# A block's result leaves PSUM through ScalarE instead of VectorE in the first layer

## What was changed

ScalarE's `block_out`, used until now in the second layer only, is called in both layers, ahead of `block_in` and `block_gelu` in a tick. VectorE's `block_out` and its calls are gone.

```diff
@@ scalar
             def blocks_tick(l, tick, expert=None):
-                if l == 1 and (b := block_at(tick, DOWN + 1)) is not None:
+                if (b := block_at(tick, DOWN + 1)) is not None:
                     block_out(l, b)
                 if (b := block_at(tick, 0)) is not None and b % 2 == 0:
                     block_in(l, b)
@@ vector
-            def block_out(l, b):
-                at = l * BLOCKS + b
-                e.wait_ge(s_l2, at + 1)
-                if at >= RR:
-                    e.wait_ge(s_sent[b % RR], 16 * (at // RR))
-                e.tensor_copy(res[:, b % RR, :], po[:, 0:D]).then_inc(s_res, 1)
-
-            def blocks_tick(l, tick):
-                if (b := block_at(tick, DOWN + 1)) is not None:
-                    block_out(l, b)
-
@@ vector, scan_group
-                    if (tick := tick_at(g, n)) is not None:
-                        blocks_tick(0, tick)
...
-                    for tick in range(CLOSE, BLOCKS + DRAIN):
-                        blocks_tick(0, tick)
```

## The program it belongs to

```python
# first layer, mixer: a selective scan with 16 states per channel
A_bar = jnp.exp(delta[..., None] * A)
Bx = (delta * x)[..., None] * B_sel[:, :, None, :]
_, all_h = lax.associative_scan(_assoc_op, (A_bar, Bx), axis=1)
y = jnp.sum(C_sel[:, :, None, :] * all_h, axis=-1)
...
# first layer, experts
h = jnp.einsum('td,ndh->tnh', xt, w1) + b1
h = jax.nn.gelu(h, approximate=False)
out_all = jnp.einsum('tnh,nhd->tnd', h, w2) + b2
sel = jnp.take_along_axis(out_all, top_i[:, :, None], axis=1)
out = (sel * top_w[:, :, None]).sum(axis=1)
...
x = x + attn(xn) + ffn(xn)
```

## Baseline

| | before |
|---|---|
| median of 3 runs | 825.48 us |
| the profiled execution: its own time / its span | 829.28 us / 827.5 us |
| busy of the span: TensorE, VectorE, ScalarE, GpSimd | 606.2, 675.0, 511.0, 471.5 us |
| VectorE scan, 128x512 (L1382) | 1213 ns each |
| ScalarE gelu of the first layer, 128x512 (L705) | 599 ns each, 72 times |
| ScalarE gelu of the second layer, 128x128 (L702) | 388 ns each |
| ScalarE decay, 128x510 (L683) | 708 ns each, 128 times |
| ScalarE copy of `px`, 128x512 (L691) | 598 ns each |

### Its profile

One profiled execution on the slowest core, in us unless ns is written; L12 is line 12 of the kernel. 1 busy time (PEld: TensorE's weight loads), 2 busy tenths in 40 slices (PEclk: granted clock), 3 DMA queues, 4 the chain that ended last, 5 costly groups with the idle time before them and its releaser, 6 DMA issues.

```text
span 827.5 us, 16485 instructions
## 1 busy us (share of the span) xinstructions
PE 606.2 (73%) x4572; PEld 455.6 (55%) x4572; DVE 675.0 (82%) x1215; ACT 511.0 (62%) x1133; POOL 471.5 (57%) x488
## 2 busy tenths in 40 slices
PE   3661176678988989898998486748888878888850
PEld 2440032256656666575676486737767667767640
DVE  6998989998988888788887999588876966877916
ACT  2684599186766868485644456638676475565634
POOL 2321478658687878688786313053665655656630
PEclk9785579999999999999999567558898999999985
DMA  8413234554554444544446703011111111111119
GB/s 230 145 40 130 56 96 106 121 134 126 131 122 126 128 122 121 136 114 130 118 115 177 199 19 90 1 35 27 38 35 35 42 33 39 38 40 36 38 55 266
DMA packets 69075, 78.40 MB, mean 95 GB/s; under 512 B 10880, under 2 KB 44006, under 8 KB 68992
## 3 DMA queue, kind: packets, MB, share of 16 engines
q1 hardware_dynamic: 54176, 57.25, 25.5%
q0 software_dynamic: 9216, 17.85, 8.3%
q10 hardware_dynamic: 5600, 2.24, 1.0%
HBM read 62.36 MB, written 15.99 MB: 95 GB/s over the span
## 4 chain that ended last, share of the span: by engine, by line
PE 22%; ACT 9%; DVE 8%; issue 5%; another core or an unknown queue 4%; DMA 2%; ACTq 2%; POOL 0%; SPq 0%; POOLq 0%; DVEq 0%
PE po L973 5%; ACT arena L702 3%; PE ph L957 3%; PE pb L973 2%; PE pb L927 2%; PE ph L959 2%; PE pb L1078 2%; PE ph L958 2%; ACT work L814 1%; PE ph L1104 1%; DMA big<-results 1%; DVE x L1273 1%; ACT L702 1%; ACTq L376 1%
## 5 line engine op out<-in xcount | busy, mean ns | idle before, releaser
L540 POOL DMA_INDIRECT results<-res,pair_of x144 | 148.3, 1030 | 112.3 <-ACT res L713 71.5
L534 POOL DMA_INDIRECT xrow<-rows,row_of x144 | 141.8, 984 | 64.7 <-issue 29.9
L957 PE MATMUL ph<-xrT,w1h 128*128 128x128 f16 x576 | 118.8, 229 | 20.5 <-issue 10.6
L973 PE MATMUL po<-w2f,arena 128*128 x864 | 130.5, 296 | 1.3 <-issue 1.3
L958 PE MATMUL ph<-xrT,w1h 128*128 128x128 f16 x576 | 117.4, 227 | 6.0 <-issue 6.0
L959 PE MATMUL ph<-xrT,w1l 128*128 128x128 f16 x576 | 117.5, 227 | 4.2 <-issue 4.2
L1382 DVE TENSOR_TENSOR_SCAN work<-decay,pb 128x512 f32<-128x512 f32 x86 | 104.3, 1213 | 15.2 <-PE pb L927 11.1
L702 ACT ACTIVATE arena<-ph,b 128x128 f32<-128x128 f32 x288 | 83.5, 388 | 53.6 <-remote 30.5
L927 PE MATMUL pb<-work,idf 128*128 128x512 f32 x214 | 115.0, 628 | 1.0 <-DVE x L1417 0.6
L973 PEld LDWEIGHTS po<-w2f,arena 128*128 128x128 f32 x864 | 110.9, 201 | 4.0 <-issue 2.3
L1374 DVE TENSOR_TENSOR pb<-work,pb 128x512 f32<-128x512 f32 x128 | 87.1, 686 | 1.6 <-PE pb L903 1.1
(11 more groups left out here) (246 smaller groups left out, 1414.2 us busy)
## 6 DMA issues: line engine op xcount, KB each, us to landing
work<-c_rows SPq DMA_DIRECT2D x64, 256.0 KB
c_ring<-c_rows SPq DMA_DIRECT2D x64, 256.0 KB
decay<-in_w SPq DMA_DIRECT2D x16, 256.0 KB
w2f<-in_w SPq DMA_DIRECT2D x8, 512.0 KB, 6.9
rows<-rows SPq DMA_DIRECT2D x16, 256.0 KB, 2.2
decay<-results SPq DMA_DIRECT2D x16, 256.0 KB, 3.4
big<-results SPq DMA_DIRECT2D x16, 256.0 KB, 4.8
xrow<-rows,row_of POOLq DMA_INDIRECT x144
```

What stands on the lines that cost most here:

```text
L534: e.indirect_dma_start(xrow[:, b % XR, :], None, rows_dram[l], bass.IndirectOffsetOnAxis(row_of[:, b:b + 1], 0)).then_inc(s_row[b % XR], 16)
L540: e.indirect_dma_start(res_dram[l], bass.IndirectOffsetOnAxis(pair_of[:, b:b + 1], 0), res[:, b % RR, :], None, bounds_check=NRES - 1, oob ...
L957: e.matmul(o, w1h[:, w], xh, start=(l == 1), stop=False)
L973: ins = e.matmul(o, hid_f[:, b % FR, c * P:(c + 1) * P], w2f[:, bass.ds(en * HID + (l * NE * HID + c * D), D)], start=False, stop=(c == HC ...
```

## A guess before measuring

It took no single engine as full in the first layer's scan groups, with TensorE at 87%. VectorE's relief -10, TensorE's stalls +18 and later weight casts +1 made +9 us on 825.5: 834.5 us, range 815 to 852.

## On the chip

The kernel now needs 8.2% more time.

The changed kernel takes 894.98 us (median of 10, 888.67 to 899.2) against 826.21 us (median of 10) for the kernel before: a ratio of 1.082, 95% interval 1.078 to 1.086. It is 8% slower.

A forecast was written before the change was run, and what follows sets the result against it.

The forecast's parts named there:

- A batch holds TensorE 1.5 us: First layer's scan groups: TensorE's down-projection waits for ScalarE's copy, 1.5 us at each of 24 decay batches, 35 us lost.
- Half of the stalls is absorbed by idle time: First layer's scan groups: TensorE's existing idle time, some 5 us in 40, absorbs half of 35 us, leaving 18 us.
- VectorE's relief gives 10 us: First layer's scan groups: VectorE loses 72 copies, some 20 us of work, of which 10 us reach the end.
- The end of the layer costs 1 us: Behind the drain, ScalarE starts its weight casts a few us later, costing 1 us more.

The follow-up runs named there:

- the base: The kernel before the change with Relu for Gelu in the first layer and no Gelu table reloads, copies on VectorE: 836.08 us, ratio 1.000.
- the split: The changed kernel with only the 22 copies first behind a decay batch given back to VectorE, the other 50 on ScalarE: 834.41 us, ratio 1.008.

## Review

### Why the prediction was wrong

The kernel was forecast at 834.5 us, 9 us slower, and came out 68.8 us slower. The direction and the path were right: the copy waits behind a batch on ScalarE, and TensorE's next down-projection waits for the copy. Two steps of the sum failed, the mean hold of a batch and the half of it that idle time was to absorb, and one cost, the slower clock, was not in it.

**The main cause.** In the first layer TensorE may not start a block's down-projection before the block ahead of it is copied out of PSUM, the memory that TensorE writes to. The change put that copy on ScalarE at the head of a tick (one step of the pipeline of blocks), and in 22 places a batch of decays with two table loads, 5.4 us, stands directly ahead of it. TensorE stands still until the batch is over: 74.0 us in 24 waits, of which 72.3 us in 22 at these places, where it had waited 16.5 us in 20 for VectorE's copy. With only the 22 copies that follow a batch on ScalarE the kernel took 900.33 us (827.69 before, same chip); with only those 22 given back to VectorE, 834.41 us; with all 72 on ScalarE but at the end of the tick, ahead of the batch, 840.64 us; and with the batches cut to 2.5 us (Relu for Gelu, no table loads), the copy at the head of the tick cost nothing that the medians show (837.47 against 836.08 us).

**A batch holds TensorE 1.5 us (forecast).** It was 3.3 us at each of 22 places. The 1.5 us was the mean of two places in the trace of before, 2.6 and 0.3 us, and these two do not stand for the rest. At the same two places the changed kernel waits 3.15 us (at 361.65) and 0.71 us (at 372.65), so the reading of each was near; but only four of the 22 places are of the cheap kind (0.7 to 0.9 us after the change), and the other eighteen wait 3.15 to 6.65 us. The forecast's own reckoning, the end of the batch plus 0.4 us less the start of TensorE's next down-projection, redone at all 22 places of the trace of before, gives 61.0 us, 2.8 us each, with 0.3 to 0.9 us at the four and 1.7 to 5.1 us at the eighteen. So the sampling failed first; the rest, 0.5 us a place, comes on top in the changed kernel, and its cause was not isolated.

**Half of the stalls is absorbed by idle time (forecast).** Little was. Outside of the wait for the copy TensorE was idle 36.5 - 16.5 = 20.0 us of the stage before and 86.7 - 74.0 = 12.7 us after: 7.3 of 57.5 us came back. TensorE's list is in order, and behind the held down-projection stand the row spreads that VectorE needs, so a stall of TensorE becomes one of VectorE (49.6 us behind the spreads, 1.1 us before) and not a use of its slack. With 61.0 us in place of 35, but half of it still absorbed, the forecast's sum would have been +22 us; so this step carries more of the miss than the sampling.

**The clock (not in the forecast).** TensorE was busy 284.3 us instead of 268.5 for the same matmuls, 15.8 us more, at a mean granted clock of 0.92 instead of 0.98: it fell to 1.2 GHz in long stalls or shortly behind them, and eight matmuls behind one took 2.07 us instead of 1.11. With only the 22 copies behind a batch given back to VectorE, the other 50 on ScalarE, the clock was 0.98 and the busy time 268.7 us.

**VectorE's relief gives 10 us (forecast).** No run shows a gain. With all copies off VectorE and TensorE's wait for them nearly as in the base (18.4 against 17.7 us in the stage, both with the short batches) the kernel was 0.2% slower than its base, within what can be told apart; whether a gain was there and was used up by the handoffs stays open. The work was also overcounted: VectorE's busy time in the whole kernel fell by 12 us (675.0 to 663.0), not by 72 x 0.28 = 20 us. A copy's row is 0.28 us long, but the next instruction's row starts 0.18 to 0.21 us after it in 70 of 72 cases of the trace of before, so the rows overlap. TensorE, busy 268.5 of 305 us, was fuller there than VectorE with 259.8.

**The end of the layer costs 1 us (forecast).** It does not show: from the last addition of the scan to the end it was 827.5 - 455.1 = 372.4 us before and 889.0 - 520.9 = 368.1 us after. A term of 1 us is too small to be told from these two traces.

In the two traces the sum closes: 57.5 us more wait for the copy, 7.3 less of other waits, 15.8 us more busy time make 66 us in the stage, and the rest of the kernel is 4 us shorter. That is 61.5 us between the two traced executions; the medians differ by 68.8. The parts are read from one trace of each kernel. What keeps the version with the copy at the end of the tick 1.5% and the split 0.8% above the kernel before was not isolated.

### What to carry to other kernels

When work moves to another engine, cost its place in that engine's list, not its duration: what is the longest thing that can stand directly ahead of it, and how much work does the engine that waits for it have left at that moment? Here 22 copies of 0.27 us cost 70 us behind batches of 5.4 us, and nothing that the medians show behind batches of 2.5 us. Read that slack at every such place of the trace, not at two: here all 22 gave 2.8 us a batch where the two gave 1.5. Count idle time as absorbing a stall only if the engine has other work that it may do meanwhile; with a list in order it had none. And if a stall of TensorE lasts several microseconds, add the slower matmuls that follow it.

### What the runs showed of the hardware

A stall of TensorE was paid a second time: after 5.96 us without a matmul the next ones ran at half of the clock for about 4 us of work. After a stall of 3.59 us the first nine matmuls still ran at full clock, and the lower clock came 1.2 us later and lasted 3.5 us. Over the stage TensorE was busy 15.8 us longer for the same matmuls, on top of the waits. A PSUM copy of 128x128 took ScalarE 0.27 us (median 266 ns), slightly less than VectorE's 0.28 us; the forecast had bounded it by the 0.39 us of a gelu of that size. And a switch of ScalarE's table cost 1.28 us all told, 5.4 us for a batch of four decays between two switches.
